# A two-phase expert kernel: no fills of the regions' ends, and another split of its last step

**Trace summary.** How to read it: one execution, slowest core, us unless ns; L and a number is a source line. 1 busy time by engine, 2 the same in 40 slices (tenths; PEclk the granted TensorE clock), 3 DMA queues, 4 the chain that set the end, 5 groups by cost and what they waited for, 6 DMA issues and landing times. The chain is left out here.

```text
span 348.9 us, 6292 instructions
## 1 busy us (share of the span) xinstructions
PE 277.1 (79%) x1629; PEld 234.6 (67%) x1629; DVE 244.6 (70%) x733; ACT 147.9 (42%) x345; POOL 155.0 (44%) x172
## 2 busy tenths in 40 slices
PE   0488979999999999959986940398899829979940
PEld 0467868888888788848865930386787729968820
DVE  7686757789869977984895781077577817969850
ACT  3433434344434333433423620177576604646510
POOL 2767334445885587256263065033243312434350
PEclk9859999999999999989988585599899967999995
DMA  7547921110321243033327037589982148999930
GB/s 286 182 141 200 278 63 34 53 38 16 134 90 54 89 149 97 2 121 122 93 91 258 17 125 296 166 280 317 288 265 91 42 134 253 300 304 294 302 112 0
DMA packets 26193, 53.85 MB, mean 154 GB/s; under 512 B 4635, under 2 KB 8731, under 8 KB 25568
## 3 DMA queue, kind: packets, MB, share of 16 engines
q1 hardware_dynamic: 18080, 31.61, 29.9%
q0 software_dynamic: 8080, 21.84, 17.7%
HBM read 30.26 MB, written 27.90 MB: 167 GB/s over the span
## 5 line engine op out<-in xcount | busy, mean ns | idle before, releaser
L458 ACT ACTIVATE aT_hi<-p_aT 128x512 fp32r<-128x512 f32 x19 | 11.4, 598 | 61.1 <-PE p_aT L991 47.4
L1065 PE MATMUL p_y<-ctx_hi,aT_hi 128*128 x76 | 33.2, 437 | 1.6 <-DVE rec L707 1.6
L1066 PE MATMUL p_y<-ctx_lo,aT_hi 128*128 x76 | 31.4, 413 | 0.0
L1065 PE MATMUL p_h<-ctx_hi,xT_hi 128*128 x72 | 30.0, 416 | 1.4 <-ACT xT_hi L454 1.4
L364 POOL DMA_INDIRECT rows_a<-rec,dest x19 | 19.0, 998 | 24.2 <-DVE rec L778 19.5
L853 DVE TENSOR_TENSOR xT_lo<-p_xT,xT_hi 128x512 fp32r<-128x512 f32 x22 | 15.0, 683 | 20.4 <-ACT xT_hi L500 18.8
L344 POOL DMA_INDIRECT xin<-x,gather_row x19 | 20.2, 1064 | 20.3 <-DVE rec L707 16.3
L1066 PE MATMUL p_h<-ctx_lo,xT_hi 128*128 x72 | 28.4, 395 | 0.0
L1110 PE MATMUL p_xT<-ident,pair_x_late 128*128 128x128 f32 x48 | 8.4, 302 | 22.9 <-DMA pair_x_late<-rows_a 14.6
L382 POOL DMA_INDIRECT out<-xin,pair_x_late x14 | 13.6, 972 | 27.8 <-DVE xin L885 27.8
L500 ACT ACTIVATE xT_hi<-p_xT 128x512 fp32r<-128x512 f32 x22 | 13.0, 591 | 28.9 <-PE p_xT L1110 28.5
(11 more groups left out here) (246 smaller groups left out, 850.4 us busy)
## 6 DMA issues: line engine op xcount, KB each, us to landing
pair_sum<-sums_b SPq DMA_DIRECT2D x22, 256.0 KB
whole<-ctx_t SPq DMA_DIRECT2D x4, 1024.0 KB, 6.1
pair_x_late<-rows_b SPq DMA_DIRECT2D x14, 258.0 KB
pair_x_early<-rows_a SPq DMA_DIRECT2D x12, 258.0 KB
pair_x_late<-rows_a SPq DMA_DIRECT2D x10, 258.0 KB
whole<-w_up SPq DMA_DIRECT2D x4, 576.0 KB, 6.2
rows_a<-fill SPq DMA_DIRECT2D x8, 258.0 KB
rows_b<-fill SPq DMA_DIRECT2D x8, 258.0 KB
```

The lines of the kernel that those rows point to most:

```text
L1065: nc.tensor.matmul(to, hi(i), w_hi(i), start=(i == 0), stop=False)
L1066: nc.tensor.matmul(to, hi(i), w_lo(i), start=False, stop=False)
```

**Old kernel.**

| what | us |
|---|---|
| median of 3 runs (range) | 350.52 (350.43 to 352.26) |
| the profiled execution, its time | 350.69 |
| the profiled execution, its span | 348.9 |
| busy TensorE (share) | 277.1 (79%) |
| busy VectorE | 244.6 (70%) |
| busy ScalarE | 147.9 (42%) |
| busy GpSimd | 155.0 (44%) |

**Computes.**

```python
x = x + xattn(layernorm(x), token_ids, ctx, ctx, ctx)   # 2048 tokens of 512; one of 4 experts, by the token's id
h = layernorm(x)
scores = softmax(h @ G)                                  # 8 experts
value, indices = top_k(scores, 2)                        # w: value at the two chosen, else 0
gate = silu(einsum('bsh,efh->bsef', h, gate_w))          # f = 64
up = einsum('bsh,efh->bsef', h, up_w)
out = einsum('bsef,bse,ehf->bsh', gate * up, w, down_w)
lr = einsum('bsh,erh->bser', h, lora_A)                  # r = 16
x = x + out + einsum('bser,bse,ehr->bsh', lr, w, lora_B)
```

**Modification.** The ends that depend on the counts are no longer filled. A region's last step starts at most at its count less 128, so that its rows may overlap those of the step before; the rows that the step before has done (`surplus`) get a destination that is dropped (`off_limit`, added by GpSimd ahead of each store). Only the first 128 rows of each region and the spare one are filled, at fixed places, early in the kernel: 24 fills. The lists are worked out on all 128 partitions instead of one. `places` is split, its first half being `pair_gates`, and the order of the work between the first layer and the pair steps is another one.

`mean_back` is gone: in phase A VectorE adds the centred row itself, and in phase B ScalarE evicts TensorE's result with gate and mean (`evict`) to the result's slot, to which VectorE adds the sum three iterations later. There are ten result slots in a buffer of their own instead of six in `xin`, and loads of pairs run eight steps ahead of those of the sums, not three.

```diff
-ARING, YRING, ORING = 14, 6, 6
+ARING, YRING, ORING = 14, 6, 10
+SUMS_BEHIND, FINISH_BEHIND = 8, 3
...
+            sp.wait_ge(fill_ready, 1)
+            for row in (*range(0, DUMMY, CAP), DUMMY):
+                rows = slice(row, row + P)
+                sp.dma_start(rows_a[rows, :], fill_a).then_inc(filled, 16)
+                sp.dma_start(rows_b[rows, :], fill_b).then_inc(filled, 16)
+                sp.dma_start(sums_b[rows, :], fill_b[:, 0:D]).then_inc(filled, 16)
+            row_of = {}
...
-            def fill_region(phase, e):
-                row = sp.value_load(fill_row[0:1, phase, e:e + 1], min_val=0, max_val=DUMMY)
-                if phase == 0:
-                    sp.dma_start(rows_a[bass.ds(row, P), :], fill[:, 0:ROW]).then_inc(filled_a, 16)
-                else:
-                    sp.dma_start(rows_b[bass.ds(row, P), :], fill[:, META:REC]).then_inc(filled_b, 16)
-                    sp.dma_start(sums_b[bass.ds(row, P), :], fill[:, META:META + D]).then_inc(filled_b, 16)
-
+                sp.dma_start(pair_sum[:, n % YRING, :],
+                             sums_b[bass.ds(row_of.pop(s), P), :]).then_inc(sum_landed[n % YRING], 16)
+
+            sp.wait_ge(filled, 3 * 16 * (NB + 1))
...
-            for e in range(NB):
-                fill_region(0, e)
             for i in range(RRING):
                 sp.wait_ge(scattered_a[i], 16 * rec_users(i, STEPS))
-            sp.wait_ge(filled_a, 16 * (NB + 1))
-            for s in range(EARLY, PAIRS + 3):
+            for s in range(EARLY, PAIRS + SUMS_BEHIND):
                 if s == PHASE:
                     for i in range(RRING):
                         sp.wait_ge(scattered_b[i], 16 * rec_users(i, STEPS))
-                    sp.wait_ge(filled_b, 2 * 16 * (NB + 1))
                 if s < PAIRS:
                     load_pair(s)
-                if s - 3 == PHASE:
+                if s - SUMS_BEHIND == PHASE:
                     for i in range(ORING):
                         sp.wait_ge(stored[i], 16 * ((PHASE - i + ORING - 1) // ORING))
-                if s - 3 >= PHASE:
-                    load_sum(s - 3)
-                if EARLY + 2 <= s < EARLY + 2 + NB:
-                    fill_region(1, s - EARLY - 2)
+                if s - SUMS_BEHIND >= PHASE:
+                    load_sum(s - SUMS_BEHIND)
...
+                if t == 0:
+                    pool.wait_ge(filled, 3 * 16 * (NB + 1))
...
+                rows = pair_meta(s, DEST).bitcast(U32)
+                if s >= EARLY:
+                    if s == EARLY:
+                        pool.wait_ge(surplus_ready, 1)
+                    rows = dest_now[:, s % ORING:s % ORING + 1]
+                    nc.gpsimd.tensor_tensor(rows, pair_meta(s, DEST).bitcast(U32), off_limit[:, s - EARLY:s - EARLY + 1],
+                                            ALU.add).then_inc(dest_taken, 1)
+                    pool.wait_ge(dest_taken, s - EARLY + 1)
...
-            def mean_back(s):
-                if s >= 2:
-                    sc.wait_ge(pair_done, s - 1)
-                nc.scalar.activation(x1_pair[:, s % 2, :], pair_x_of(s), ACT.Identity,
-                                     bias=pair_meta(s, MEAN)).then_inc(x1_back, 1)
+            def evict(s):
+
+                sc.wait_ge(o_ready, s + 1)
+                if s >= ORING:
+                    sc.wait_ge(stored[s % ORING], 16 * (s // ORING))
+                nc.scalar.activation(pair_out[:, s % ORING, :], p_o[s % 2][:], ACT.Identity, bias=pair_meta(s, MEAN),
+                                     scale=pair_meta(s, GATE)).then_inc(evicted, 1)
...
+                if PHASE <= i - 2 < PAIRS:
+                    evict(i - 2)
                 if i + 2 < PAIRS:
                     hi2(i + 2)
-                if i < PHASE:
-                    mean_back(i)
...
+                nc.vector.tensor_scalar(limit[:, :, 0:NB], count, -float(P), 0.0, ALU.add, ALU.max)
+                nc.vector.tensor_copy(limit[:, :, NB:NB + 1], region_row[:, :, NB:NB + 1])
...
+                nc.vector.scalar_tensor_tensor(pair_row[:, EARLY:PHASE], at_row[:, 0, 0:REST], taken_row[:],
+                                               at_limit[:, 0, 0:REST], ALU.add, ALU.min)
+                step(nc.vector.tensor_tensor(pair_row[:, PHASE:PAIRS], at_row[:, 1, :], at_limit[:, 1, :], ALU.min), do)
...
+                nc.vector.scalar_tensor_tensor(surplus[:, 0:REST], at_row[:, 0, 0:REST], taken_row[:],
+                                               pair_row[:, EARLY:PHASE], ALU.add, ALU.subtract)
+                step(nc.vector.tensor_tensor(surplus[:, REST:REST + PHASE], at_row[:, 1, :], pair_row[:, PHASE:PAIRS],
+                                             ALU.subtract), do)
+                nc.vector.tensor_scalar(off_limit[:], surplus[:], part_f[:], float(NOWHERE), ALU.is_gt,
+                                        ALU.mult).then_inc(surplus_ready, 1)
...
             def pair_finish(s):
-                if s >= ORING:
-                    dve.wait_ge(stored[s % ORING], 16 * (s // ORING))
-                dve.wait_ge(o_ready, s + 1)
+                to = pair_out[:, s % ORING, :]
                 if s < PHASE:
-                    dve.wait_ge(x1_back, s + 1)
-                    other = x1_pair[:, s % 2, :]
+                    if s >= ORING:
+                        dve.wait_ge(stored[s % ORING], 16 * (s // ORING))
+                    dve.wait_ge(o_ready, s + 1)
+                    last = nc.vector.scalar_tensor_tensor(to, p_o[s % 2][:], pair_meta(s, GATE), pair_x_of(s),
+                                                          ALU.mult, ALU.add)
                 else:
                     n = s - PHASE
+                    dve.wait_ge(evicted, n + 1)
                     dve.wait_ge(sum_landed[n % YRING], 16 * (n // YRING + 1))
-                    other = pair_sum[:, n % YRING, :]
-                nc.vector.scalar_tensor_tensor(pair_out[:, s % ORING, :], p_o[s % 2][:], pair_meta(s, GATE), other,
-                                               ALU.mult, ALU.add).then_inc(pair_done, 1)
+                    last = nc.vector.tensor_tensor(to, to, pair_sum[:, n % YRING, :], ALU.add)
+                last.then_inc(pair_done, 1)
...
+                if PHASE <= i - 2 - FINISH_BEHIND < PAIRS:
+                    pair_finish(i - 2 - FINISH_BEHIND)
...
-                        places(b)
+                        pair_gates(b)
+                        if k < STEPS - 1:
+                            places(b)
...
-            lo_act(STEPS - 1)
+            last = len(BATCHES) - 1
             residual(STEPS - 2)
             statistics2(STEPS - 2)
+            lo_act(STEPS - 1)
+            places(last - 1)
             lo2(0)
             early_list(1)
             choose(STEPS - 3)
-            lo2(1)
             residual(STEPS - 1)
             statistics2(STEPS - 1)
+            lo2(1)
             combine(0)
             gate_up(0)
             choose(STEPS - 2)
             lo2(2)
+            al2(0)
+            choose(STEPS - 1)
+            owners(last)
             combine(1)
-            al2(0)
             gate_up(1)
-            choose(STEPS - 1)
-            owners(len(BATCHES) - 1)
+            pair_gates(last)
+            pair_finish(0)
+            places(last)
+            al2(1)
             combine(2)
-            al2(1)
             gate_up(2)
             lo2(3)
-            pair_finish(0)
-            places(len(BATCHES) - 1)
             whole_lists()
             lo2(4)
-            for i in range(3, PAIRS + 2):
+            for i in range(3, PAIRS + 2 + FINISH_BEHIND):
...
-                if s >= 2:
+                if 2 <= s < PHASE + 2:
                     pe.wait_ge(pair_done, s - 1)
+                elif s >= 2:
+                    pe.wait_ge(evicted, s - 1 - PHASE)
...
-            route(STEPS - 2)
             pe.wait_ge(w2_lo_ready, PIECES)
             up(0)
+            route(STEPS - 2)
+            turn_x2(STEPS - 1)
             tx(2)
-            turn_x2(STEPS - 1)
-            up(1)
             ta(0)
             route(STEPS - 1)
-            up(2)
-            ta(1)
-            tx(3)
+            up(1)
             down(0)
             total(len(BATCHES) - 1)
             rank(len(BATCHES) - 1)
+            ta(1)
+            up(2)
+            tx(3)
```

More of the change, by code:

```diff
@@ L59 @@
 REST = PHASE - EARLY
-assert (YRING * D + (ARING - EARLY) * ROW + REC) <= E1 * CTX
+assert YRING * D + (ARING - EARLY) * ROW <= E1 * CTX and ORING * D <= E1 * CTX
 UP_PIECES = 2 * KB
@@ L79, in sem @@
             return stack.enter_context(nc.semaphore(name))
+        with nc.sbuf_tensor("pair_out", [P, ORING, D], F32) as pair_out:
+            pass
         with nc.sbuf_tensor("whole", [P, E1 * CTX + KB * E2 * 2 * UP + E2 * D], F32) as whole:
@@ L159, in build @@
         slot, slot_lo, slot_hi = (scrap(1980 + TILES * i, TILES).bitcast(I32) for i in range(3))
[L162 to L172, removed]
```

(112 more changed lines are left out.)

29 lines of the change are left out of this document (8 added, 21 removed).

**After the run.** The edit saved 4.6% of the run time.

The changed kernel takes 334.34 us (median of 4 runs, 333.3 to 335.71) against 350.48 us before (median of 4, 349.02 to 352.26): a ratio of 0.954, 95% interval 0.948 to 0.960. The predicted time was 323 us, so the way was right and the size was not: 16.1 us instead of 27.5.

A forecast was written before the change was run, and what follows sets the result against it. The pair steps after the first layer, 22 of phase A and 22 of phase B, set the end; 11 + 8 + 10 - 2 - 1 = 26 us less, some more left out; 323 us predicted, 314 to 333.

The forecast's parts named there:

- the three stretches: Where the pair steps lose time: first late load 11 us, phase A 8 us, steps between the phases about 10 us.
- the forecast's sum: 11 + 8 + 10 - 2 - 1 = 26 us, with some more from shorter waits in the first layer's end left out.
- The fills cost about 11 us in front of the first late load: Before phase A: fills moved to the kernel's start hide, first late load comes at 209 to 211 instead of 220.90.
- Without the mean addition phase A runs at 2.26 us a step: Phase A, without ScalarE's mean addition and fills among the loads: 2.26 us a step instead of 2.73, 8 us less.
- Loads ahead and late additions cover the wait between the phases: Three steps between the phases, 16.5 us instead of 6.8: loads eight ahead, additions three iterations late, about 10 us less.
- phase B's step rises to 2.3 us: Phase B: ScalarE's eviction loads it about as the mean addition did; 2.3 us a step, 1 us more.
- GpSimd's extra addition fits into the step: Stores on GpSimd: their added addition fits into the step; no cost counted.
- the late additions give back some 2 us at the end: End of the kernel: VectorE's additions, three iterations late, cost some 2 us there.
- The 24 early fills might delay the first layer: Slower case: fills delay first layer's gathers and chained evictions stretch both phases to 3 us, near 354 us; slower 0.02.

**Why the prediction was right about the way and wrong about the size.**

The main cause of the measured gain: TensorE's matmuls no longer wait for loads (23.5 us of waits for DMA in the second layer before, none after), and phase A's step fell from 2.64 to 2.18 us, so that VectorE finishes 26.4 us earlier. The main cause of the miss: 9.9 us of that are lost again in a tail of stores on GpSimd, which the prediction took for 2 us. Up to VectorE's end the forecast was 28 us (11, 8, and 10 less 1) and the three stretches gave 26.4 (13.7, 4.6 and 8.1); another 1.5 us between the forecast's sum and its 323 us had no term.

- *The fills cost about 11 us in front of the first late load, and move to where they hide.* The load moved from 220.90 to 204.81 us and the fourth store of phase A by 13.7 us. But the fills were not all of it. The last tile's destinations, ahead of the fills, are ready 5.2 us earlier (196.24 instead of 201.44 us). From there to the fourth store it took 27.9 us before, 19.4 in the changed kernel and 25.5 with seven fills put back: the fills account for 6.1 us, and 2.5 us more lie between the old fills, issued in 10.28 us, and those put back, issued in 3.87. With these fills back the kernel took 337.29 us, only 3.0 more than the changed one's 334.34. Behind the first late loads of the changed kernel ScalarE stops for 5.2 us; with the fills back no such stop shows, and ScalarE idles 9.7 us there for the load. That the wait covers the stop is likely, but not shown.
- *Without the mean addition phase A runs at 2.26 us a step: 8 us less.* The mechanism was right: the stores come every 2.18 us ((260.24 - 229.67) / 14), and with the mean addition put back they come every 2.64. Phase A gained only 4.6 us, since ScalarE's stop lies in it: the first four steps after the fourth store take 14.0 us where 8.7 would do. TensorE waits 4.1 us there, and its granted clock then stands at 0.50 (1.2 GHz) until 225 us.
- *Loads ahead and late additions cover the wait between the phases, about 10 us; phase B's step rises to 2.3 us, 1 us more.* Together the stretch gained 8.1 us, near the 9. TensorE's wait of 7.3 us for a load of phase B is gone, and its granted clock, 0.50 from 282 to 290 us before, stays at 1.00 through this part. The lateness is not what the whole kernel gains by: without it the time is the same (333.65 us). The loads issued eight ahead were not put back alone, so their share is argued. The step is 2.44 us, though, because the eviction stands in a ring between ScalarE and VectorE: with the copy moved ahead of it, the kernel took 331.56 us.
- *GpSimd's extra addition fits into the step, and the late additions give back some 2 us at the end.* This is the step that failed: the loss at the end, sized at 2 us, was 9.9 us. The addition takes 0.18 us, but the store behind it waits another 0.80 us for it, so a store costs GpSimd 2.02 us instead of 1.28. That fits into a step of 2.44, and so it did not show until the end. There the late additions come in one burst of five, and six stores are left that nothing covers: 12.2 us from VectorE's end to the last store's issue, against 2.3 before. With the additions issued six stores ahead the kernel took 329.23 us, 5.1 less, and the tail 7.3 us. With the lateness taken back step by step to one iteration it took 331.47 and the tail 6.2 us. With no lateness at all it took 333.65, as the changed one within the spread: the wait for the first sum is back (5.4 us), and the tail is 4.2 us.
- *The 24 early fills might delay the first layer.* They didn't show as a loss: they are issued from 36 to 55 us, TensorE's waits up to 190 us name no load in either trace, and VectorE's waits for gathered rows there are 5.2 us against 6.4 before.

By the sum of the stretches alone, a tail of 2.3 us as before would bring the span to 322.6 us (332.5 - 9.9), which is an estimate; no run came to it, and the span of the additions issued ahead was 328.0 us. By the time of the whole kernel, the fills and the mean addition, each put back alone, are worth 3.0 and 2.8 us. The new order of the first layer's end and the loads eight ahead were not tried alone, so how the rest of the 16.1 us divides is not shown.

**What to carry to other kernels.**

An engine with slack in every step can still set the end: price what is left in its queue when the last producer stops, at that engine's own pace. Work that is deferred to hide a wait comes due in one piece; defer it at the start and catch up before the last step. Where one instruction must wait for a short one just ahead of it on the same engine, issue the short one several steps early, since here the wait (0.80 us) cost four times the work (0.18 us).

**What the runs showed of the hardware that was not expected.**

GpSimd stood still while VectorE added tensors of SBUF back to back. In the changed kernel its addition of 128 numbers took 2.56 us instead of 0.18 and ended at 310.32 us, 0.05 us after VectorE's burst of five; with the additions issued ahead, it was a store's issue that took 3.45 us instead of 0.99, in the same place, and ended 0.86 us after the burst. All five traces with such a burst have one of the two. Without lateness VectorE's additions are spread out, the last two alone standing together, and the longest issue of a store is 1.36 us. The Trainium skill, page "SBUF — State Buffer", section "Who interferes with whom", states that a VectorE instruction with two SBUF inputs contends with a GpSimd instruction that reads SBUF; the trace agrees, with the 2.56 us.

ScalarE stopped once for 4.4 to 5.2 us behind the first late loads in the changed kernel and in four of the six variants. Such stops of 4.6 to 4.7 us, with the same unnamed releaser, stand once or twice in the first layer of every trace, the kernel before included. The one behind the late loads did not show where the fills were put back, and ScalarE idled there, nor where the mean addition gave ScalarE more instructions before that place. What it waits for the traces don't name; it was not tried and stays open.
